# A four-layer graph network kernel: the second attention's residual and its normalisation change engines, and TensorE's projection moves in its order

### Which function is being tuned?

```python
x = _layernorm(x + _L0_gnn_ref(...))   # attention, leaky 0.2, softmax
x = _layernorm(x + _L1_gnn_ref(...))   # 3 rounds of gated graph convolution (GRU)
def _L2_gnn_ref(h, adj, W, a):         # the "second attention"
    Wh = jnp.einsum('bnd,de->bne', h, W)
    a1, a2 = (a[:Dout], a[Dout:])
    e = (Wh @ a1)[:, :, None] + (Wh @ a2)[:, None, :]
    e = jax.nn.leaky_relu(e, negative_slope=0.2)
    e = jnp.where(adj > 0, e, NEG_INF)
    alpha = jax.nn.softmax(e, axis=-1)
    return jax.nn.elu(jnp.einsum('bij,bjd->bid', alpha, Wh))
x = _layernorm(x + _L2_gnn_ref(...))
x = _layernorm(x + _L3_gnn_ref(...))   # scores by kind of edge, sigmoid, bias
```

### Which lines change?

POOL's two steps (x - min(x, 0), then the addition to X) become one VectorE step, X = max(x, 0) + X. The minimum is taken without the 1, the exponential without its bias of -1, and the -1 stands in the sum `y`. The normalisation goes from VectorE (`ln_norm`) to POOL (`norm`). `y`, the statistics and the root use two sets of buffers in turn, and `y` waits for the norm of two pairs before (`at(g, 4)`). VectorE's copy of `wh` (`whev`) goes ahead of `neg`. TensorE projects pair i in round i, between the transposes `pt` and the product `pv`; before, it projected pair i-1 in round i, ahead of the scores. VectorE has one drain round less, 3 for 4.

```diff
-            return XS[h], (Y[0], XS[0])[h] if S is G0 else Y[h]
+            return XS[h], (Y[0], XS[0])[h]
# TensorE
+            def features(k):
+                S = G2
+                for u in range(2):
+                    g = k * 2 + u
+                    eng.wait_ge(S["whev"], at(g, 2))
+                    for b in range(GB):
+                        last = mm(PS[:, 2 + u, cols(b)], TF(g)[:, cols(b)], VR[:])
+                    last.then_inc(S["wh"], 1)
...
-                if live(1):
-                    if i == 1:
-                        eng.wait_ge(L1["y"], ALL)
-                        eng.wait_ge(L1["xt"], at(NG - 5))
-                    for u in range(2):
-                        g = (i - 1) * 2 + u
-                        eng.wait_ge(S["whev"], at(g, 2))
-                        for b in range(GB):
-                            last = mm(PS[:, 2 + u, cols(b)], TF(g)[:, cols(b)], VR[:])
-                        last.then_inc(S["wh"], 1)
+                if i == 1:
+                    eng.wait_ge(L1["y"], ALL)
+                    eng.wait_ge(L1["xt"], at(NG - 5))
+                    features(0)
                 if live(0):
...                 # scores e, transposes pt
+                if live(0) and i > 0:
+                    features(i)
+                if live(1):
...                 # product pv
# ScalarE
-                        eng.activation(HT[:, g, :], WK[:, 14 + u, :], ACT.Exp, bias=mone[:, 0:1]).then_inc(S["eu"], 1)
+                        eng.activation(HT[:, g, :], WK[:, 14 + u, :], ACT.Exp).then_inc(S["eu"], 1)
# VectorE
-                if live(4):
-                    ln_norm(S, i - 4)
-                if live(2):
-                    for u in range(2):
-                        g = (i - 2) * 2 + u
-                        eng.wait_ge(S["ru"], at(g))
-                        eng.wait_ge(S["relu"], at(g, 2))
-                        eng.wait_ge(S["eu"], at(g, 2))
-                        eng.tensor_scalar(WK[:, 14 + u, :], WK[:, 12 + u, :], 0.0, 1.0, ALU.min, ALU.add).then_inc(S["neg"], 1)
-                if live(3):
...
-                        eng.wait_ge(S["norm"], at(g, 2))
-                        tt(Y[0][u], HT[:, g, :], flat(X[:, g]), ALU.add).then_inc(S["y"], 1)
                 if live(1):
...                 # whev, as before
+                if live(2):
+                    for u in range(2):
+                        g = (i - 2) * 2 + u
+                        eng.wait_ge(S["ru"], at(g))
+                        eng.wait_ge(S["eu"], at(g, 2))
+                        eng.tensor_scalar(WK[:, 14 + u, :], WK[:, 12 + u, :], 0.0, None, ALU.min).then_inc(S["neg"], 1)
+                    for u in range(2):
+                        g = (i - 2) * 2 + u
+                        stt(flat(X[:, g]), WK[:, 12 + u, :], 0.0, flat(X[:, g]), ALU.max, ALU.add).then_inc(S["res"], 1)
+                if live(3):
...
+                        eng.wait_ge(S["norm"], at(g, 4))
+                        stt(ln_slots(S, (i - 3) % 2)[1][u], HT[:, g, :], -1.0, flat(X[:, g]), ALU.add, ALU.add).then_inc(S["y"], 1)
...
-                    ln_stats(S, i - 3, 0)
+                    ln_stats(S, i - 3, (i - 3) % 2)
...                 # last layer's sums
-                        eng.wait_ge(G2["norm"], ALL)
+                        eng.wait_ge(G2["norm"], at(NG - 3) if isinstance(g, int) and g < 2 else ALL)
...
-                last_rounds(second_attention, 4, one_kind, 2, scores)
+                last_rounds(second_attention, 3, one_kind, 2, scores)
# POOL
+            def second_norm(i, live):
+                if live(4):
+                    norm(G2, i - 4, (i - 4) % 2)
+
+            def second_power(i, live):
+                if live(3):
+                    ln_rstd(G2, i - 3, (i - 3) % 2)
+
             def second_attention(i, live):
-                S = G2
-                if live(2):
-                    for u in range(2):
-                        g = (i - 2) * 2 + u
-                        eng.wait_ge(S["neg"], at(g))
-                        tt(WK[:, 12 + u, :], WK[:, 12 + u, :], WK[:, 14 + u, :], ALU.subtract).then_inc(S["relu"], 1)
-                    for u in range(2):
-                        g = (i - 2) * 2 + u
-                        eng.wait_ge(S["relu"], at(g))
-                        tt(flat(X[:, g]), WK[:, 12 + u, :], flat(X[:, g]), ALU.add).then_inc(S["res"], 1)
-                if live(3):
-                    ln_rstd(S, i - 3, 0)
+                second_norm(i, live)
+                second_power(i, live)

             def biased(p, live):
+                r = p + PAIRS + 1
+                if r < PAIRS + 4:
+                    second_norm(r, lambda k: r - k < PAIRS)
...
-            last_rounds(second_attention, 3, last_round, 2, biased)
+            last_rounds(second_power, 3, last_round, 2, biased)
```

More of the change, by code:

```diff
@@ L185, in graph_kernel @@
         L1 = sems("l1", "sum xt ztf" + TAIL)
-        G2 = sems("g2", "e wh pt pv small leaky gmx exp ptev whev rden ht ru neg eu relu res" + TAIL)
+        G2 = sems("g2", "e wh pt pv small leaky gmx exp ptev whev rden ht ru neg eu res" + TAIL)
         L3 = sems("l3", "g e c small lk al pv xb xc" + TAIL)
@@ L984, in ln_stats @@
                     part(S, p, h)
-            def ln_norm(S, i):
-                eng.wait_ge(S["shift"], at(i))
-                for u in range(2):
[L989 to L993, removed]
             credit(eng, I, "a1 z2 kev xtl")
@@ L998, in _ @@
             credit(eng, L1, "y bn part sqr agg")
-            credit(eng, G2, "leaky gmx rden whev neg y bn part sqr agg norm")
+            credit(eng, G2, "leaky gmx rden whev neg res y bn part sqr agg")
             credit(eng, L3, "g c lk y bn part sqr agg")
@@ L1104, in second_attention @@
                                           negate=True).then_inc(S["gmx"], 1)
-                if live(4):
-                    ln_norm(S, i - 4)
-                if live(2):
-                    for u in range(2):
-                        g = (i - 2) * 2 + u
-                        eng.wait_ge(S["ru"], at(g))
-                        eng.wait_ge(S["relu"], at(g, 2))
-                        eng.wait_ge(S["eu"], at(g, 2))
-                        eng.tensor_scalar(WK[:, 14 + u, :], WK[:, 12 + u, :], 0.0, 1.0, ALU.min, ALU.add).then_inc(S["neg"], 1)
-                if live(3):
-                    for u in range(2):
-                        g = (i - 3) * 2 + u
-                        eng.wait_ge(S["eu"], at(g))
-                        eng.wait_ge(S["res"], at(g))
-                        eng.wait_ge(S["norm"], at(g, 2))
-                        tt(Y[0][u], HT[:, g, :], flat(X[:, g]), ALU.add).then_inc(S["y"], 1)
                 if live(1):
@@ L1126, in second_attention @@
                         eng.tensor_copy(WK[:, 10 + u, :], PS[:, 2 + u, :]).then_inc(S["whev"], 1)
+                if live(2):
[8 more added lines that the diff above has]
+                if live(3):
+                    for u in range(2):
+                        g = (i - 3) * 2 + u
+                        eng.wait_ge(S["eu"], at(g))
+                        eng.wait_ge(S["res"], at(g))
+                        eng.wait_ge(S["norm"], at(g, 4))
+                        stt(ln_slots(S, (i - 3) % 2)[1][u], HT[:, g, :], -1.0, flat(X[:, g]), ALU.add, ALU.add).then_inc(S["y"], 1)
+                if live(1):
                     eng.wait_ge(S["exp"], at(i * 2 - 1))
@@ L1253, in _ @@
             with eng.If(more == 0):
-                last_rounds(second_attention, 4, one_kind, 2, scores)
+                last_rounds(second_attention, 3, one_kind, 2, scores)
             with eng.Else():
-                drained(PAIRS, 4, second_attention)
+                drained(PAIRS, 3, second_attention)
                 eng.wait_ge(G2["ht"], ALL)
@@ L1280, in _ @@
             credit(eng, L1, "pw rstd shift")
-            credit(eng, G2, "pw rstd shift relu res")
+            credit(eng, G2, "pw rstd shift norm")
             credit(eng, L3, "xb pw rstd shift")
@@ L1292, in ln_rstd, with norm @@
                 tt(shift[:, h, :], msum[:, h, :, 0], nrstd[:, h, :], ALU.mult).then_inc(S["shift"], 1)
-            def first_norm(p, h):
-                S = G0
+            def norm(S, p, h):
                 eng.wait_ge(S["shift"], at(p))
@@ L1311, in first_round @@
                 if 0 <= i - 3 < PAIRS:
-                    first_norm(i - 3, (i - 3) % 2)
+                    norm(G0, i - 3, (i - 3) % 2)
                 if 0 <= i - 4 < PAIRS - 1:
@@ L1343, in _ @@
                 ln_rstd(L1, PAIRS - 2 + h, h)
-            def second_attention(i, live):
-                S = G2
-                if live(2):
-                    for u in range(2):
-                        g = (i - 2) * 2 + u
-                        eng.wait_ge(S["neg"], at(g))
-                        tt(WK[:, 12 + u, :], WK[:, 12 + u, :], WK[:, 14 + u, :], ALU.subtract).then_inc(S["relu"], 1)
-                    for u in range(2):
```

(13 more changed lines are left out.)

### What does the profiler show before the change?

One profiled execution on the slowest core, in us unless ns is written; L12 is line 12 of the kernel. 1 busy time (PEld: TensorE's weight loads), 2 busy tenths in 40 slices (PEclk: granted clock), 3 DMA queues, 4 the chain that ended last, 5 costly groups with the idle time before them and its releaser, 6 DMA issues.

```text
span 560.5 us, 10885 instructions
## 1 busy us (share of the span) xinstructions
PE 452.8 (81%) x3131; PEld 311.0 (55%) x3131; DVE 455.0 (81%) x1038; ACT 411.6 (73%) x974; POOL 327.5 (58%) x368
## 2 busy tenths in 40 slices
PE   2668999949899999999999888857899786376761
PEld 1545888835445555545555455436787675266651
DVE  2995799994688888888899898874389999889872
ACT  2793688875778887666666799887898886546874
POOL 1000188899746666666666676661266777737772
PEclk9986999998989999999999999977999997879875
DMA  9950003443322223332220000000000000001332
GB/s 223 295 140 1 1 3 76 62 54 77 75 58 57 56 56 61 67 61 56 56 39 2 1 1 1 1 2 0 1 2 2 1 2 0 1 1 39 94 94 80
DMA packets 79634, 26.58 MB, mean 47 GB/s; under 512 B 53472, under 2 KB 79584, under 8 KB 79584
## 3 DMA queue, kind: packets, MB, share of 16 engines
q1 hardware_dynamic: 78096, 25.25, 21.0%
q10 hardware_dynamic: 1488, 0.72, 0.5%
HBM read 9.18 MB, written 4.19 MB: 24 GB/s over the span
## 4 chain that ended last, share of the span: by engine, by line
DVE 30%; PE 28%; POOL 14%; issue 9%; ACT 7%; DVEq 0%; POOLq 0%; ACTq 0%
PE PS L360 28%; POOL ipow L1287 6%; DVE stats L965 5%; DVE WK L955 5%; DVE X L991 3%; DVE mdif L970 2%; POOL WK L1327 2%; DVE WK L1120 2%; POOL WK L1324 2%; ACT WK L889 2%; DVE mdif L955 2%; DVE HT L1140 1%; DVE WK L1126 1%; POOL X L1300 1%; DVE stats L1172 1%
## 5 line engine op out<-in xcount | busy, mean ns | idle before, releaser
L1287 POOL TENSOR_TENSOR ipow<-pvar,half 128x8 f32<-128x8 f32 x32 | 56.7, 1773 | 111.8 <-DVE pvar L955 111.7
L360 PE MATMUL PS<-TP,HW 128*128 (+1 forms) x432 | 111.5, 386 | 12.4 <-DVE WK L955 11.2
L360 PE MATMUL PS<-WK,CW 128*128 128x512 f16 x432 | 109.6, 381 | 0.0
L1324 POOL TENSOR_TENSOR WK<-HT,WK 128x512 f32<-128x512 f32 x48 | 62.3, 1298 | 56.5 <-ACT WK L818 54.3
L675 ACT ACTIVATE WK<-PS 128x512 f32<-128x512 f32 (+1 forms) x128 | 70.9, 592 | 18.6 <-PE PS L360 11.8
L1327 POOL TENSOR_TENSOR WK<-WK 128x512 f32<-128x512 f32 x48 | 74.2, 1545 | 3.8
L1150 DVE TENSOR_TENSOR TP<-HT,TP (+1 forms) x48 | 57.2, 1192 | 18.7 <-ACT TP L675 17.3
L360 PEld LDWEIGHTS PS<-WK,CW 128*128 128x128 f16 (+1 forms) x432 | 42.6, 99 | 52.1 <-issue 1.9
L360 PEld LDWEIGHTS PS<-TP,HW 128*128 128x128 f16 x432 | 40.7, 98 | 53.2 <-DVE TP L1150 12.4
L370 PE MATMUL PS<-idf,X 128*128 128x128 f32 x256 | 43.0, 305 | 20.6 <-ACT X L865 8.5
L839 ACT ACTIVATE WK<-PS,brz 128x512 f32<-128x512 f32 x48 | 32.8, 684 | 33.1 <-PE PS L360 33.0
(11 more groups left out here) (126 smaller groups left out, 1066.0 us busy)
## 6 DMA issues: line engine op xcount, KB each, us to landing
WK<-in_adj_dram SPq DMA_DIRECT2D x16, 256.0 KB, 5.3
X<-in_x_dram SPq DMA_DIRECT2D x16, 256.0 KB, 5.6
out_dram<-WK SPq DMA_DIRECT2D x16, 256.0 KB, 2.3
NP<-TP SPq DMA_TRANSPOSE x48, 3.1
NP<-in_L_gnn_w_ih_dram ACTq DMA_DIRECT2D x1, 192.0 KB, 4.4
NP<-in_L_gnn_w_hh_dram ACTq DMA_DIRECT2D x1, 192.0 KB, 5.7
NP<-in_L_gnn_weight_dram ACTq DMA_DIRECT2D x1, 192.0 KB, 7.0
NP<-in_L_gnn_W_dram ACTq DMA_DIRECT2D x2, 64.0 KB, 3.1
```

The lines of the kernel that those rows point to most:

```text
L360: return eng.matmul(o, lhsT, rhs, start=start, stop=stop, skip_group_check=True)
L1287: tt(ipow[:, h, :], pvar[:, h, :], half[:], ALU.pow).then_inc(S["pw"], 1)
L1324: tt(WK[:, 10 + u, :], HT[:, g, :], WK[:, 6 + u, :], ALU.subtract).then_inc(GR["d"], 1)
```

### What were the times without the change?

| what | value |
|---|---|
| median of 3 runs | 563.03 us (560.03 to 563.65) |
| the profiled execution | 562.38 us, its span 560.5 us |
| mean granted TensorE clock | 0.93 |
| busy, share of span | PE 81%, DVE 81%, ACT 73%, POOL 58% |
| chain that ended last | DVE 30%, PE 28%, POOL 14%, issue 9%, ACT 7% |

### What was expected?

VectorE was taken to bound the steady rounds, and TensorE after the change. Some 8 us from six rounds plus 6 us from the drain and the round before it gave 14 us: 549 us, range 541 to 557 us, 8 times in 10.

### Did it help?

Faster: a run takes 2.7% less time than it did.

| kernel | median | ratio to before, 95% interval |
|---|---|---|
| before | 562.48 us (560.03 to 563.65, 4 runs) | |
| after | 547.19 us (545.89 to 547.61, 4 runs) | 0.9732 (0.9695 to 0.9769) |

What follows compares the result with a forecast made beforehand.

Steps and rivals of the forecast that it cites:

- What bounds the stretch: Steady round of the second attention: VectorE sets the pace, busy 11.40 of 11.60 us; TensorE has 9.83, ScalarE 9.58 us.
- What VectorE sheds: Steady round: normalisation of 2.13 us leaves VectorE, a residual step of 1.28 us comes; 0.85 us less.
- some 1 us: Steady round: most of a 128x8 VectorE step's 1.13 us beside POOL's work goes, some 1 us more gained.
- TensorE's projection fills its wait for the weights: Steady round: TensorE's 1.42 us wait for the copied weights ahead of its product is filled by its projection.
- TensorE should set the new round, about 10.2 us: Steady round after the change: TensorE's 9.83 us plus gaps between matmuls set about 10.2 us; VectorE needs about 9.6 us.
- The drain: Drain and the round before it: two buffer sets break VectorE's chain and normalisations leave it; 6 us gained.
- six rounds of 1.4 us: Steady rounds of the second attention: 1.4 us less each, over six rounds some 8 us.
- The way to the other side: Steady rounds: POOL's short operations delay VectorE, TensorE's clock falls to 0.79; 0.8 us more each, 568 us; slower by over 1%: 0.02.

### Why the prediction held

The forecast was 549 us, 541 to 557, faster by 14 us; the measured time is 547.2 us, 15.3 us less.

- **What bounds the stretch, right.** The forecast took VectorE for the engine that sets the steady round of the second attention before the change. It had next to no pause in a round of 11.57 us; with its load cut, its round is 9.27 us. Five rounds of the stretch took 57.2 us and take 47.2 us. This is the main cause: 10.0 of the 15.3 us. Two kernels in between show that the round follows VectorE while it is the longest: 9.99 us with nothing but POOL's passes left out of the old kernel, and 11.20 us, 1.21 us more, with the fused residual on VectorE and the normalisation there too.
- **What VectorE sheds, right in kind, one term small.** The normalisation went nearly as priced (2.06 us for 2.13 us), the fused residual came as priced (1.21 to 1.29 us). The forecast gave "some 1 us" for small steps that POOL held up; it was 1.56 us (0.77 and 1.13 us, now 0.17 us each), the largest part of the 2.30 us that a round lost: the two moves by themselves net 0.8 us, and the minimum beside POOL's normalisation gives 0.2 us back. With nothing done but POOL's two passes left out of the old kernel, it took 551.0 us for 561.9 us and the round 9.99 us, both small steps at 0.17 us. The Trainium skill, "SBUF — State Buffer", section "SBUF: two separate sides", says that VectorE and GpSimd share a pair of SBUF ports under an exclusive lock, which a VectorE operation with two SBUF inputs needs against a GpSimd operation that reads SBUF. The traces agree in this: it was 128x8 steps with both inputs in SBUF that grew from 0.17 us, the first to 0.77 us, until one of POOL's passes had ended (the step ended at 451.59 us, the pass at 451.56 us), while the 128x512 maximum that reads PSUM and SBUF stayed at 1.28 us a pair of groups.
- **The parts need each other.** With the normalisation on POOL and the residual left there too, the kernel took 563.9 us, slower than before (ratio 1.0043, 1.0020 to 1.0067). With the residual on VectorE and the normalisation left there too, 557.1 us. With both moved but one set of buffers, 558.1 us, since VectorE then waits 1.61 us a round for POOL's normalisation of the pair before. Only all three give 547.2 us.
- **"TensorE's projection fills its wait for the weights", wrong.** With the projection put back at the head of TensorE's round the kernel took 547.7 us, no measurable difference, and the wait of 1.42 us was 0.25 us in that kernel as well. The wait had come from ScalarE, which stood 1.94 us a round for POOL's residual: with nothing but POOL's two passes left out of the old kernel it was 0.25 us too.
- **"TensorE should set the new round, about 10.2 us", right in kind, too long.** The forecast added gaps between matmuls to TensorE's busy 9.83 us. TensorE's projection starts 9.66 us apart in the new trace (423.08, 432.75, 442.41 and 452.07 us), in step with ScalarE, which the forecast did not name, and the chain that ended last runs through these two in the steady rounds. VectorE goes round in 9.27 us only because TensorE is ahead of it when the steady rounds begin; it gains 0.4 us a round on TensorE. With more than 8 pairs it would have to fall in with the 9.66 us (an estimate from these rows; with the projection back at the head of TensorE's round it did so at once, 9.64 and 9.73 us). A steady round of VectorE gained 2.3 us, one of TensorE 1.9 us, and not 1.4. By the same estimate a further cut of VectorE's work would gain little in this stretch; no run tried it.
- **The drain, right in sum, half right in reason.** The forecast gave 6 us to the drain and the round before it, and 8 us to six rounds of 1.4 us. The drain shrank by 5.4 us and the round before it by 2.2 us, which is counted in the 10.0 us above; the four rounds ahead of these gained 7.8 us, 0.9 us in the first and 2.3 us in each of the others. So the 8 us came from fewer rounds than forecast and more in each, and that these two misses cancel was luck. It said that two sets of buffers break the chain of normalisation, sum, statistics and root. They did, for VectorE: it has pauses there now. But in the last three rounds the chain went over to POOL (22.72 us busy of 23.80), whose normalisations now stand in line with the biased inputs of the last layer, and those rounds gained only 0.9 us. There VectorE's small steps grow again beside POOL's two-input passes of the last layer (1.26 and 1.12 us at 494.69 and 496.07 us, the passes from 494.66 to 497.17 us). With the last two normalisations alone back on VectorE they took 22.1 us, and the kernel 544.8 us.
- **The way to the other side did not come.** The fear was that POOL's short operations would delay VectorE's steps while TensorE's clock fell. POOL's operations were the ones held up for the most part (0.566 us each for 0.456 us over the whole kernel, 5.86 us for 3.65 us for a pair in a steady round), VectorE's minimum, residual and sum took some 0.3 us more a round, and POOL had the time: 8.06 us busy of 9.30. The clock was 1.00 through the steady rounds, and 0.80 in the drain against 0.82 before.
- The last layer by itself took 47.9 us for 47.2 us, at a granted clock of 0.72 for 0.75, with the same work; no run here isolates that 0.7 us.

### What carries over to other kernels?

When VectorE is full, look at its smallest steps: where a 128x8 operation takes 1 us instead of 0.17 us, see whether a GpSimd pass ends when it ends; moving that pass may be worth more than moving VectorE's own work. Here GpSimd's short operations of one tensor input, with slack in the round, cost VectorE less than its long passes over two tensors did. Give a result that changes engine a second buffer, since it now comes later. A busy engine without pauses need not be the one that sets the pace: compare how far apart each engine's rounds start. After such a move look for the place where the new owner stands in line with something else, here the rounds woven with the next layer.

### What did the runs show of the hardware?

- A small VectorE step that meets a row of GpSimd passes waits for one pass or for all of them. With four passes of 1.25 us close together a 128x8 step took 5.14 us, until the last had ended; one round earlier in the same trace steps of 1.33, 1.19 and 1.18 us got in after one pass each, and before the change steps of 0.77 and 1.13 us did. No run shows what decides.
- Eight short GpSimd operations in a row, in after, let VectorE's 128x512 steps with two SBUF inputs through (1.28 to 1.38 us for two, 1.28 us undisturbed), and were themselves stretched from 3.65 to 5.86 us. VectorE's minimum, with one SBUF input, took 0.96 us for 0.75 us beside them.
- GpSimd's subtraction of 128x512 took 1.79 us on average before the change. That is a mixture: in a steady round the first took 2.59 us (from 446.51 us, beside VectorE's sum of the same size with two SBUF inputs) and the second 1.27 us. While VectorE was the one held, two took 2.50 us.
